# Reordering the end of attention and the start of the expert loop in a fused cross-attention and mixture-of-experts kernel

### Which function is being tuned?

```python
def attention(q, ctx):            # q = layernorm(x); per head, hd = 8
    q1, q2 = project(q, wq1), project(q, wq2)
    k1, k2 = project(ctx, wk1), project(ctx, wk2)
    vp = project(ctx, wv)
    attn = softmax(q1 @ k1.T / sqrt(hd)) - gain * softmax(q2 @ k2.T / sqrt(hd))
    o = attn @ vp
    o = (o - mean(o)) / sqrt(var(o) + 1e-5)        # per head
    return o.reshape(B, S, D) @ wo.T

def ffn(x):
    probs = softmax(x @ gate_w)
    vals, idx = top_k(probs, 2)
    combine = scatter(idx, vals / sum(vals))
    return sum(combine[:, e] * (silu(x @ w1s[e]) @ w2s[e]) for e in range(8))

x = x + attention(layernorm(x), ctx)
x = x + ffn(layernorm(x))
```

### What was edited?

The transposes, copies and gate of batches 11-13 (group 3) leave step 15 and come after the last mix. The row block moves from GpSimd to VectorE, at the end of a step. The scatters of parts 1 and 2 are spread differently over GpSimd's steps 13 to 15. TensorE turns the norm of batch 15 and projects it before it turns tiles 0 and 1 and runs up(0); ScalarE and VectorE follow in that order. SyncE writes the eight zero blocks before the loads of tiles 12 to 14. In steps that neither gate nor rank, the keys are turned and copied ahead of the third maximum.

```diff
@@ -384,15 +384,16 @@
             for k in range(count):
                 load_tile(k, k)
             for j in range(AHEAD, N_FIRST, AHEAD):
+                if j == 3 * AHEAD:
+                    sp.wait_ge(pads_ready, 1)
+                    sp.load(entry[:E], pad_row[0:1, :])
+                    for e in range(E):
+                        row = sp.snap(entry[e], min_val=e * REGION, max_val=e * REGION + N_TOK)
+                        sp.dma_start(slots[bass.ds(row, T), :], zeros[:, 0:ROW]).then_inc(padded, 16)
                 for k in range(read_entries(j)):
                     load_tile(j + k, k)
                     load_up(j + k, k)
 
-            sp.wait_ge(pads_ready, 1)
-            sp.load(entry[:E], pad_row[0:1, :])
-            for e in range(E):
-                row = sp.snap(entry[e], min_val=e * REGION, max_val=e * REGION + N_TOK)
-                sp.dma_start(slots[bass.ds(row, T), :], zeros[:, 0:ROW]).then_inc(padded, 16)
             sp.wait_ge(tiles_ready, 2)
             count = read_entries(N_FIRST)
             load_up(N_FIRST, 0)
@@ -490,11 +491,6 @@
                 pool.wait_ge(xt_turned, b)
                 nc.gpsimd.tensor_tensor(xn[:, :], xc_sb[:, b, :], col[:, 3, b:b + 1].broadcast_to([128, D]), ALU.mult).then_inc(xn_ready, 1)
 
-            def rows(b):
-                pool.wait_ge(ln_s, 2 * b + 2)
-                nc.gpsimd.tensor_scalar(rows_x[:, 0, b, 0:D], y_sb[:, b, :], moments[:, b, 0:1], col[:, 5, b:b + 1],
-                                        ALU.subtract, ALU.mult).then_inc(rows_made, 1)
-
             def copy_rows(b):
                 pool.wait_ge(rows_made, b + 1)
                 nc.gpsimd.tensor_copy(rows_x[:, 1, b, 0:D], rows_x[:, 0, b, 0:D]).then_inc(rows_copied, 1)
@@ -516,11 +512,11 @@
                     if 9 <= i < 12:
                         dispatch(0, 3 * (i - 9) + k, 1)
                     if i == 13:
-                        dispatch(1, k, 1)
+                        dispatch(1, (0, 2, 3)[k], (2, 1, 1)[k])
                     if i == 14:
-                        dispatch(1, (3, 4, 6)[k], (1, 2, 2)[k])
+                        dispatch(1, (4, 6, 7)[k], (2, 1, 1)[k])
                     if i == 15:
-                        dispatch(2, (0, 4, 6)[k], (4, 2, 0)[k])
+                        dispatch(2, (0, 4, 5)[k], (4, 1, 1)[k])
 
                 if most:
                     copy_q(i + 2)
@@ -531,8 +527,6 @@
                     split_keys(i + 3)
                     normalise(i + 3)
                 scatter(1)
-                if i >= 2:
-                    rows(i - 2)
                 if tail:
                     head_scale(i - 1)
                 if i >= 3:
@@ -544,7 +538,6 @@
                 step(i, (i + 2) % LIVE, most=i < B - 2, next_x=i < B - 3)
             step(B, 0, most=False, next_x=False)
             copy_rows(B - 2)
-            rows(B - 1)
             copy_rows(B - 1)
 
             last_result = pool.to_reg(TOP * N_TOK - 1)
@@ -751,10 +744,12 @@
                     gate(GATED_AT[i])
                 if i in RANKED_AT and most:
                     rank(RANKED_AT[i])
+                if most and i not in GATED_AT and i not in RANKED_AT:
+                    turn_keys(i + 2)
                 maxima(2)
                 score_mix(i, u, 2)
                 maxima(3)
-                if most:
+                if most and (i in GATED_AT or i in RANKED_AT):
                     if i in GATED_AT:
                         pe.wait_ge(route_read, 2 * GATED_AT[i] + 1)
                     if i in RANKED_AT:
@@ -772,8 +767,6 @@
                 maxima(5)
                 score_mix(i, u, 5)
                 maxima(6)
-                if i == B - 1:
-                    turn_rows(3)
                 mix(i, u, 0)
                 mix(i, u, 1)
                 score_mix(i, u, 6)
@@ -794,8 +787,9 @@
             mix(B - 1, (B - 1) % LIVE, 2)
             mix(B - 1, (B - 1) % LIVE, 3)
             project_out(B - 2)
+            turn_mix(B - 1)
+            turn_rows(3)
             gate(3)
-            turn_mix(B - 1)
 
             def turn_tile(j):
 
@@ -835,13 +829,13 @@
 
             pe.wait_ge(weights_loaded, 16 * E)
             pe.wait_ge(max_found, 8 * B)
-            turn_tile(0)
-            turn_tile(1)
-            up(0)
             for j in range(3):
                 read_expert(j)
             turn_norm(B - 1)
             project_out(B - 1)
+            turn_tile(0)
+            turn_tile(1)
+            up(0)
             turn_rows(4)
             gate(4)
             turn_rows(5)
@@ -954,8 +948,10 @@
                 exp(i, 1)
                 if first:
                     first_scales(7, 3, EARLY, B)
+                if most and i not in GATED_AT and i not in RANKED_AT:
+                    keep_keys(i + 2)
                 exp(i, 2)
-                if most:
+                if most and (i in GATED_AT or i in RANKED_AT):
                     keep_keys(i + 2)
                 exp(i, 3)
                 exp(i, 4)
@@ -964,8 +960,6 @@
                 if tail2:
                     scales(i - 2)
                 exp(i, 5)
-                if i == B - 1:
-                    keep_rows(3)
                 exp(i, 6)
                 if most:
                     keep_q(i + 2, m, 1)
@@ -991,13 +985,14 @@
                 after(act, down_done, j - 1)
                 nc.scalar.activation(hid_t[u][:, :, :].rearrange("p c s -> p (c s)"), p_mix[u][:, :], ACT.Silu).then_inc(silu_done, 1)
 
+            keep_rows(3)
             scales(B - 2)
             head_scale(B - 1)
+            keep_norm(B - 1)
             keep_tile(0)
+            scales(B - 1)
             keep_tile(1)
-            keep_norm(B - 1)
             keep_rows(4)
-            scales(B - 1)
             nc.scalar.preload_act_table_set("silu_and_others")
             keep_rows(5)
             silu(0)
@@ -1103,6 +1098,11 @@
             def moments_of(b):
                 dve.wait_ge(ln_v, 2 * b + 1)
                 nc.vector.bn_aggr(moments[:, b, :], stats[:, :]).then_inc(ln_v, 1)
+
+            def rows(b):
+                dve.wait_ge(ln_s, 2 * b + 2)
+                nc.vector.tensor_scalar(rows_x[:, 0, b, 0:D], y_sb[:, b, :], moments[:, b, 0:1], col[:, 5, b:b + 1],
+                                        ALU.subtract, ALU.mult).then_inc(rows_made, 1)
 
             normalise(0)
             dve.wait_ge(preset, PRESET)
@@ -1274,8 +1274,12 @@
                 maxima(5, 6, 7)
                 if more:
                     keep_max(i + 1)
+                if i == B - 1:
+                    rows(i - 2)
                 if tail:
                     sum_squares(i - 1)
+                if 2 <= i < B - 1:
+                    rows(i - 2)
 
             def count_tiles(counts, less, n0, cumulative):
 
@@ -1357,11 +1361,13 @@
             stats_of(B - 2)
             moments_of(B - 2)
             sum_squares(B - 1)
-            keep_dest(0)
-            keep_dest(1)
+            rows(B - 2)
             residual(B - 1)
             stats_of(B - 1)
             moments_of(B - 1)
+            keep_dest(0)
+            keep_dest(1)
+            rows(B - 1)
             keep_dest(2)
             keep_dest(3)
             keep_logits(3)
```

### Where does the old version spend its time?

One profiled execution on the slowest core, in us unless ns is written; L12 is line 12 of the kernel. 1 busy time (PEld: TensorE's weight loads), 2 busy tenths in 40 slices (PEclk: granted clock), 3 DMA queues, 4 the chain that ended last, 5 costly groups with the idle time before them and its releaser, 6 DMA issues.

```text
span 332.9 us, 6880 instructions
## 1 busy us (share of the span) xinstructions
PE 262.9 (79%) x2020; PEld 209.3 (63%) x2020; DVE 182.9 (55%) x545; ACT 169.8 (51%) x402; POOL 144.7 (43%) x268
## 2 busy tenths in 40 slices
PE   0666889998998998898989773467989699999700
PEld 0453656676666776676667441247989699999700
DVE  6168857877768787768887792023631111111225
ACT  2223556876777666866786654224333233333423
POOL 4320203532544154648642667321577744444500
PEclk9996799999999999999999998565999799999955
DMA  4981011110111001111110105102477666676066
GB/s 117 297 239 32 2 36 37 32 27 16 29 34 35 13 22 35 44 32 46 49 33 19 52 18 174 50 8 79 146 201 201 200 200 188 186 189 180 16 186 194
DMA packets 40790, 30.76 MB, mean 92 GB/s; under 512 B 5157, under 2 KB 34603, under 8 KB 40754
## 3 DMA queue, kind: packets, MB, share of 16 engines
q1 hardware_dynamic: 38482, 26.11, 29.7%
q0 software_dynamic: 2272, 4.22, 3.6%
HBM read 19.60 MB, written 6.71 MB: 79 GB/s over the span
## 4 chain that ended last, share of the span: by engine, by line
PE 48%; DVE 13%; DMA 9%; issue 7%; POOL 6%; SPq 6%; ACT 4%; POOLq 0%; DVEq 0%
PE p_mix L821 11%; DVE nmax L1070 5%; PE p_max L618 5%; PE p_v L642 5%; DMA k_p<-k_t 5%; PE p_v L832 5%; PE p_b L832 5%; SPq L346 4%; PE p_x L587 3%; PE p_mix L631 3%; POOL slots L511 3%; PE p_b L660 2%; DMA ctx_sb<-results 2%; PE p_k L594 1%; ACT on_t L917 1%
## 5 line engine op out<-in xcount | busy, mean ns | idle before, releaser
L1070 DVE TENSOR_REDUCE nmax<-p_max 128x4 f32<-128x512 f32 x128 | 85.3, 681 | 12.2 <-PE p_max L618 11.5
L904 ACT ACTIVATE prob<-p_mix 128x512 f32<-128x512 f32 x128 | 72.6, 596 | 19.5 <-PE p_mix L631 18.3
L618 PE MATMUL p_max<-k_p,u_t 128*128 128x512 f32 x128 | 53.6, 444 | 8.4 <-DMA k_p<-k_t 6.2
L631 PE MATMUL p_mix<-u_t,k_p 128*128 128x256 f32 x256 | 57.1, 314 | 2.2 <-DMA u_t<-nmax_t 1.6
L557 POOL DMA_INDIRECT results<-ys,dest x39 | 38.0, 974 | 37.0 <-DVE dest L1346 30.3
L631 PEld LDWEIGHTS p_mix<-u_t,k_p 128*128 128x128 f32 x256 | 41.4, 193 | 13.6 <-ACT prob L904 7.2
L992 ACT ACTIVATE hid_t<-p_mix 128x512 f32<-128x512 f32 x39 | 23.3, 597 | 52.2 <-PE p_mix L821 52.2
L821 PE MATMUL p_mix<-xs_t,w 128*128 128x128 f32 x312 | 46.2, 294 | 2.8 <-ACT xs_t L986 2.8
L821 PEld LDWEIGHTS p_mix<-xs_t,w 128*128 128x128 f32 x312 | 40.3, 202 | 5.1 <-issue 3.1
L511 POOL DMA_INDIRECT slots<-rows_x,slot x32 | 32.0, 1000 | 9.2 <-issue 7.5
L642 PE MATMUL p_v<-prob,v_pad 128*32 128x256 f32 x512 | 35.1, 393 | 0.0
(11 more groups left out here) (174 smaller groups left out, 435.0 us busy)
## 6 DMA issues: line engine op xcount, KB each, us to landing
w<-in_L_ffn_w1s_dram SPq DMA_DIRECT2D x39, 256.0 KB
k_p<-k_t SPq DMA_DIRECT2D x64, 64.0 KB
xs<-slots SPq DMA_DIRECT2D x39, 64.5 KB, 2.7
w_all<-in_L_ffn_w2s_dram SPq DMA_DIRECT2D x8, 256.0 KB, 5.3
x_sb<-results SPq DMA_DIRECT2D x4, 256.0 KB, 4.1
ctx_sb<-results SPq DMA_DIRECT2D x4, 256.0 KB, 5.2
out_dram<-y_sb SPq DMA_DIRECT2D x4, 256.0 KB, 2.7
x_sb<-in_x_dram SPq DMA_DIRECT2D x1, 768.0 KB
```

What stands on the lines that cost most here:

```text
L618: nc.tensor.matmul(p_max[k % 2][:, :], u_t[u][:, g, t, :], k_p[u][:, g, :, :].rearrange("p q s -> p (q s)"), start=True, stop=True).then_i ...
L631: m = nc.tensor.matmul(p_mix[h % 2][:, 256 * k:256 * k + 256], k_p[u][:, h // 2, HALF * (h % 2) + k, :], u_t[u][:, h // 2, :, :].rearrange ...
L904: nc.scalar.activation(prob[:, h // 2, HALF * (h % 2):HALF * (h % 2) + HALF, :].rearrange("p k n -> p (k n)"), p_mix[h % 2][:, :], ACT.Exp ...
L1070: nc.vector.tensor_reduce(nmax[:, :, k % G, k // G], p_max[k % 2][:, :].rearrange("p (n s) -> p n s", s=S), AX.X, ALU.max, negate=True).th ...
```

### How fast was the old version?

| what | before |
|---|---|
| time, median of 3 runs (range) | 334.94 us (334.38 to 335.51) |
| profiled execution: its time, its span | 334.86 us, 332.9 us |
| TensorE matmul busy (share of the span) | 262.9 us (79%) |
| VectorE busy | 182.9 us (55%) |
| ScalarE busy | 169.8 us (51%) |
| GpSimd busy | 144.7 us (43%) |
| attention | to about 226 us of the span |
| expert loop | from about 222 us to near 315 us |

### What happened to the run time?

Run time went down by 3.5%.

The changed kernel takes 322.92 us (median of four runs, 320.51 to 325.06); the kernel before took 334.66 us beside it (332.94 to 335.51). The ratio is 0.9654, with a 95% interval of 0.9575 to 0.9732. The profiled execution took 322.78 us, its span 320.7 us, 12.2 us less than before. Some executions fall into a slower state: the medians are of all runs, the ratios of the fast ones alone.

The account below looks back on a forecast made before the run. The prediction took the end of attention as bound by order, TensorE idling 8.04 us for GpSimd's row block 13. Sum: 334.9 - 8.5 - 1.5 - 0.6 = 324.3 us, between 320.0 and 329.0 us.

Parts of the forecast that it names:

- The largest term: End of attention: norm of batch 14 turned near 207.6 instead of 216.16 us, expert loop starting 8.5 us sooner.
- Behind the norm its step: After the norm of batch 14: gate moved gains 0.6 us, up(0) leaving the chain 2.04, about 2.5 us come back.
- this step: Row blocks on VectorE in attention: an estimated 0.3 us each, fitting into its 14.3 us of projection waits, nothing lost.
- The step predicted: Ahead of the norm of batch 15: up(0), 2.04 us, leaves the chain; copy, table load and first SiLU queue behind it.
- the term that failed: Expert loop: early zero blocks start tile 12 about 4 us later, eating half of a 3 us stall; 1.5 us gained.
- Its term for the keys: Attention: TensorE waits 6.0 us for placed keys, mostly after steps keeping the old order; 0.6 us gained.

### Why was the prediction right, and where a term was off?

The prediction was 324.3 us, between 320.0 and 329.0; measured were 322.92. Its sum had 8.5 us for the end of attention and the start of the expert loop, 1.5 us for writing the eight zero blocks earlier in the loop, and 0.6 us for the steps of attention. The profiled span lost 7.9 us in the first, 0.3 us in the rest of the loop, 3.9 us in the steps of attention and 0.1 us in the tail. The largest term and its mechanism were right. The other two were not, and that the total came so near is in part luck, since they missed in opposite directions.

**The main cause is the seam between attention and the expert loop.** From the last turn of the maxima (the transpose that ends step 14) to the first down product it shrank from 34.3 to 26.5 us, because TensorE no longer idles for a row block that GpSimd makes behind its scatters. Before, a chain of orders held it: TensorE waited 8.04 us in step 15 for row block 13, GpSimd made that block only behind the six scatters of step 15, the last two exponentials of attention stood behind TensorE's wait, ScalarE's scale for batch 14 behind the exponentials, and so the norm of batch 14 behind all of it. The prediction had the norm of batch 14 turned 8.6 us sooner; apart from what attention gained, it was 8.9 us (12.8 less 3.9). Behind the norm its step was off: it had 0.6 and 2.04 us gained and 2.5 us paid back (8.7 us in all, which it wrote as 8.5), so nearly nothing. From the norm of batch 14 to the first down product the kernel before needed 14.39 us and the changed one needs 15.38, 1.0 us more. The second half of the last mix, 16 products, takes 1.94 us there instead of 1.07, at a granted clock of 0.50.

**Which part does it.** The prediction gave one figure for all the moves together and did not say which of them are needed. Their gains don't add. With only the transposes put back in step 15 the kernel took 324.1 us and TensorE waited 0.79 us; with only the row blocks put back on GpSimd it took 326.0 us and the seam was 25.7 us; with both put back it took 331.6 us (ratio 0.995), TensorE waited 4.79 us and the seam was 31.2 us. Either the row block is made off the scattering engine, or TensorE asks for it later: one suffices, and the second adds nothing to the seam. Together they are worth 4.7 us of it. The other 3.2 us are left for the rest of the change; its new spread of scatters, which takes two scatters of 1.27 us from ahead of row block 13, fits (the norm of batch 14 comes 2.8 us sooner after the last turn of the maxima), but it was not run alone.

**Row block on VectorE.** The prediction took 0.3 us each and put them into VectorE's waits: the row block takes 0.35 us, and VectorE's wait for the projection fell from 14.3 to 11.3 us while attention got shorter. With the row blocks back on GpSimd the wait was 14.7 us, so this step was right. The block was 0.80 us on GpSimd. The Trainium skill, in "Trainium Architecture — The Big Picture", section "The five engines, in one table", calls GpSimd 2 times slower than VectorE at streaming elementwise work; the trace agrees, with 0.80 against 0.35 us, 2.3 times.

**The norm of batch 15 ahead of tile 0.** The step predicted was that up(0), 2.04 us, leaves the chain and about 2.5 us come back because the copy of batch 14's turned rows and the table load queue behind it. With only that order undone the norm of batch 15 came 2.0 us later and the first down product 0.1 us later (15.46 against 15.38 us after the norm of batch 14). The mechanism was right, and this part of the change brings nothing.

**The zero blocks: the term that failed.** The prediction gave 1.5 us, on the ground that a late start of tile 12 would stall TensorE for only half of the 3 us lost at tile 15. The stall at tile 12 is 2.56 us, that at tile 15 was 2.53. After the eight zero blocks SyncE issues tile 12's load at 239.72, 1.3 us after the last of them, and TensorE can turn the tile only at 243.79: the load takes 4.03 us to land, where the page's median of a tile is 2.8 us. Tile 15's load in the kernel before was issued only when the zero blocks had landed (3.51 us), but took 1.80 us itself. So the landing that was taken off the path came back as a slower load. With only the zero blocks put back the wait returned to tile 15, at 2.92 us, and the loop was 0.3 us longer; over all profiles the loop took 82.7 us in the two kernels with late blocks and 82.9 us in the mean in the six with early ones, so no gain shows. The blocks need about 4 us of one queue that must also fetch the next tiles; to move them is to choose which tile pays. The Trainium skill says in "DMA: Bandwidth & Descriptors", section "Anatomy of one DMA — SWDGE (gpsimd) path", that the DMA engines do not wait on semaphores and that the sequencer that issues waits instead; that fits tile 12's load standing in SyncE's order behind the wait for the pads and their eight issues.

**Attention: a gain from where none was expected.** The prediction counted 0.6 us from turning the keys earlier, and for the row blocks only that nothing would be lost. The profile has 3.9 us; four profiles of kernels with the same attention steps have 2.5 us in the mean (162.62 less 160.15). The three kernels with row blocks on GpSimd, the one before among them, took 36.7 to 37.2 us for steps 7, 10 and 13, and the five with row blocks on VectorE took 34.3 to 34.9 us, also the one that turned its keys late. So about 2.3 us came from the row blocks leaving GpSimd, which the prediction put at nothing. Why just these steps gain is not shown. Its term for the keys is not borne out: in the other twelve steps the two kernels with late keys took 125.8 us each, and the six with early keys 124.3 to 126.3 us. TensorE's wait for placed keys fell from 6.0 us (seven times) to 1.7 us (three times), 2.8 of these 4.3 us after steps whose order of keys did not change, and it was 2.3 to 3.0 us in the three other kernels with the same attention steps. A wait that shrinks on an engine is not yet time gained.

The span fell by 12.2 us where the sum had 10.6: the steps of attention gave 3.3 us more than their term and the tail 0.1 us, while the loop gave 1.2 us less than the zero blocks' term and the seam 0.6 us less. Some 1.5 us of attention's surplus is the spread between profiles.

### What carries over to other kernels?

When one engine waits long for a small operation that another makes behind a row of slow issues, look for both ends: make the operation elsewhere, or ask for it later. Try the cheap one first and measure the two together and apart, since the second may add nothing. A batch of transfers moved ahead in the queue that feeds a loop only chooses which iteration stalls; count the issue time and the landing against the slack of the loop's buffers, or put it on another queue (which was not tried here). And a long operation taken out of a chain is only gained if nothing that stands behind it in its new place joins the chain again.

### What did the runs show of the hardware?

The stall of the loop costs more than its idle time. TensorE idles 2.56 us before tile 12, but the two tiles from 11 to 13 take 4.3 us too long: after the wait the granted clock in the stretch 244 to 248 us is 0.61, and eight down products take 2.07 us where they take 1.06 us at the full clock. Windows of the changed kernel (busy time of each engine, the granted clock, DMA share, GB/s):

```profile
241.00:244.00 3.00, 0.44 (x4) 0.23 (x2) 0.23 (x2) 0.60 (x1) 2.39 (x3) 0.96 0.93 179
244.00:248.00 4.00, 4.00 (x23) 3.92 (x23) 0.62 (x4) 0.66 (x2) 3.08 (x4) 0.61 0.95 310
248.00:252.00 4.00, 4.00 (x36) 3.88 (x35) 0.70 (x4) 1.47 (x5) 2.97 (x4) 1.00 0.68 200
```

The same shows at the seam. The windows of the changed kernel there:

```profile
203.00:206.00 3.00, 2.60 (x18) 1.11 (x19) 0.00 (x0) 0.47 (x2) 1.60 (x3) 0.50 0.15 50
206.00:210.00 4.00, 2.90 (x13) 2.26 (x12) 2.02 (x8) 1.35 (x5) 0.78 (x2) 0.50 0.30 66
210.00:219.00 9.00, 7.36 (x32) 6.23 (x31) 1.63 (x11) 4.41 (x12) 1.14 (x4) 0.50 0.17 44
```

After the wait of 3.04 us for the norm of batch 14 TensorE runs at a granted clock of 0.50, 1.2 of 2.4 GHz. With only the transposes of batches 11-13 put back in step 15 its waits there are 0.79 and 1.85 us, the 16 products of the last mix take 1.07 us instead of 1.94, the granted clock is 0.65 from 206 to 210 us and 0.63 from 210 to 220, and from the norm of batch 14 to the first down product it needs 14.05 instead of 15.38 us. That makes up for the 0.8 us by which the norm comes later. These are one profile of each, and gate and transposes stand in another order there, so the clock's share alone is not shown.
